# Two stages joined: edge products taken out a turn later, and the rows for the second aggregation made inside the first

### What is the reference?

```python
def _graph_conv(x, W, b, edge_src, edge_dst, edge_weight, num_nodes):
    support = x @ W
    msgs = support[edge_src] * edge_weight[:, None]
    agg = jax.ops.segment_sum(msgs, edge_dst, num_segments=num_nodes)
    return agg + b
h = _graph_conv(x, W1, b1, ...)      # 6250 x 128
h = jax.nn.relu(h)
out = _graph_conv(h, W2, b2, ...)    # 6250 x 256
...
y = mish(edge_features @ W_edge.T + b_edge)   # third part, 106250 x 256
```

### Which lines change?

The constants `PART = 90` and `BEHIND = 2` are new. In each iteration i of the first aggregation from the third on, ScalarE makes relu of 180 nodes of two iterations before, TensorE turns them, VectorE copies the rows and the DMA queue stores them; three such blocks follow behind the last addition. `stage_hidden` is gone. VectorE takes an edge product out of PSUM one turn later, behind the additions of the next turn, and ends its mish two turns later. The buffers of the group sums are three instead of two.

```diff
--- before.py
+++ after.py
@@ -52,6 +52,8 @@
 ZMAX = 20.0
 PIECE = 2
 SLACK = 2
+PART = 90
+BEHIND = 2
 SHARES = D
 NODE = D + 8
 DX = D + 16
@@ -72,6 +74,8 @@
     need = np.zeros((1, EG), np.float32)
     for (t, n), g in zip(PARTS, DUE):
         need[0, g:GROUPS] = (t + n) * P
+    for i in range(BEHIND, IT):
+        need[0, i * SLOTS:GROUPS] = np.maximum(need[0, i * SLOTS:GROUPS], (i + 1 - BEHIND) * 2 * PART)
     return need
 
 
@@ -140,7 +144,7 @@
         self.gb1 = sb("gb1_sb", [P, 1])
         dram = lambda name, shape, dt=FP32: nc.dram_tensor(name, shape, dt, kind="Internal").ap()
         self.t1 = dram("support_table", (NT * P, HID))
-        self.t2 = dram("hidden_table", (NT * P, HID))
+        self.t2 = dram("hidden_table", (IT * 2 * PART, HID))
         self.t3 = dram("node_table", (NT * P, D))
         self.mish_d = dram("edge_mish_table", (IT * MISH, P, CG, D))
         self.biased_d = dram("biased_nodes", (NT * P, D))
@@ -425,14 +429,19 @@
         edge = [sb(f"edge{r}", [P, KD, CG * P]) for r in range(MISH)]
         q = [sb(f"q{r}", [P, CG, D]) for r in range(MISH)]
         neg = [sb(f"neg{r}", [P, CG, D]) for r in range(MISH)]
-        ps = [pb(f"ps{n}", [P, W]) for n in range(2)]
+        ps = [pb(f"ps{n}", [P, W]) for n in range(3)]
         ps_z = [pb(f"pz{r}", [P, CG, D]) for r in range(2)]
         sums = c.sums
 
+        hid, rows = sb("hid", [P, 2 * PART]), sb("rows", [PART, 2, HID])
+        ps_t = pb("pt", [PART, 2, HID])
+        due, hid_ready, turned_ready, rows_ready, rows_out = sem("due"), sem("hid_ready"), sem("turned_ready"), sem("rows_ready"), sem("rows_out")
+        at_nodes = lambda m: bass.ds(m * (2 * PART), 2 * PART)
+
         gathered = [nc.alloc_semaphore(f"{name}_gathered{s}") for s in range(SLOTS)]
         hot_ready = [sem(f"hot_ready{half}") for half in range(2)]
-        ps_ready = [sem(f"ps_ready{n}") for n in range(2)]
-        ps_free = [sem(f"ps_free{n}") for n in range(2)]
+        ps_ready = [sem(f"ps_ready{n}") for n in range(3)]
+        ps_free = [sem(f"ps_free{n}") for n in range(3)]
         slot_free = sem("slot_free")
         own, act_own, neg_own = sem("own"), sem("act_own"), sem("neg_own")
         w_in, act_free = sem("w_in"), sem("act_free")
@@ -455,6 +464,10 @@
                 take(sp, neg_ready[r])
                 sp.dma_start(c.mish_d[bass.ds(i * MISH + r, 1)].rearrange("a p j d -> p (a j) d"), neg[r][:]).then_inc(neg_out[r], 16)
 
+            def store_rows(m):
+                take(sp, rows_ready)
+                sp.dma_start(c.t2[at_nodes(m), :].rearrange("(s p) d -> p s d", p=PART), rows[:]).then_inc(rows_out, 16)
+
             sp.dma_start(we[:], io["l_we"]).then_inc(w_in, 16)
             sp.dma_start(bias[:], io["l_be"]).then_inc(w_in, 16)
             for r in range(MISH):
@@ -462,15 +475,27 @@
             with sp.Fori(0, load_passes(sp)) as k:
                 for r in range(MISH):
                     load(0, r)
-                with sp.Fori(0, IT - 1) as i:
+                with sp.Fori(0, BEHIND + 1) as i:
                     for r in range(MISH):
                         load(i + 1, r)
                         store(i, r)
-                for r in range(MISH):
-                    store(IT - 1, r)
+                with sp.Fori(BEHIND + 1, IT - 1) as i:
+                    for r in range(MISH):
+                        load(i + 1, r)
+                        if r == 2:
+                            store_rows(i - (BEHIND + 1))
+                        store(i, r)
+                store(IT - 1, 0)
+                store(IT - 1, 1)
+                store_rows(IT - 2 - BEHIND)
+                store(IT - 1, 2)
+                store(IT - 1, 3)
+                for m in range(IT - 1 - BEHIND, IT):
+                    store_rows(m)
 
             for r in range(MISH):
                 sp.wait_ge(neg_out[r], 16)
+            sp.wait_ge(rows_out, 16)
 
         @block.gpsimd
         def _(pool):
@@ -504,12 +529,12 @@
                 dve.sem_inc(neg_ready[r], 1)
 
             def add(places, s):
-                take(dve, ps_ready[s % 2])
+                take(dve, ps_ready[s % 3])
                 dve.sem_inc(slot_free, 1)
                 here = sums[:, bass.ds(places[s], W)]
 
-                link(dve, nc.vector.tensor_tensor(here, here, ps[s % 2][:], ALU.add), own)
-                dve.sem_inc(ps_free[s % 2], 1)
+                link(dve, nc.vector.tensor_tensor(here, here, ps[s % 3][:], ALU.add), own)
+                dve.sem_inc(ps_free[s % 3], 1)
 
             def one_hots(i, half):
                 part_of = lambda a: a[:, bass.ds(i * (SLOTS * CG) + half * HALF_COLS, HALF_COLS)]
@@ -520,34 +545,47 @@
                                                           at_hot[half][:, 1, j:j + 1].to_broadcast([P, W]), ALU.is_equal, ALU.mult)
                 last.then_inc(hot_ready[half], 1)
 
-            def step(i):
+            def rows_of():
+                take(dve, turned_ready)
+                take(dve, rows_out, 16)
+                link(dve, nc.vector.tensor_copy(rows[:], ps_t[:]), own)
+                dve.sem_inc(rows_ready, 1)
+
+            def step(i, behind):
+                if behind:
+                    dve.sem_inc(due, 1)
                 places = places_of(nc, window, i, SLOTS)
                 for r in range(MISH):
                     for s in BEFORE[r]:
                         add(places, s)
-                    mish_begin(r)
+                    if behind and r == 3:
+                        rows_of()
                     if r % 2:
 
                         one_hots(i + 1, r // 2)
-                    mish_end((r - 1) % MISH)
+                    mish_begin((r - 1) % MISH)
+                    mish_end((r - 2) % MISH)
 
             def first():
                 places = places_of(nc, window, 0, SLOTS)
                 for n in range(2 * MISH):
-                    mish_begin(n % MISH)
                     if n < SLOTS:
                         add(places, n)
                     if n in (2, 5):
 
                         one_hots(1, n // 3)
-                    if n:
-                        mish_end((n - 1) % MISH)
-
+                    if n >= 1:
+                        mish_begin((n - 1) % MISH)
+                    if n >= 2:
+                        mish_end((n - 2) % MISH)
+
+            for n in range(3):
+                dve.sem_inc(ps_free[n], 1)
             for n in range(2):
-                dve.sem_inc(ps_free[n], 1)
                 dve.sem_inc(z_free[n], 1)
             for r in range(MISH):
                 dve.sem_inc(neg_out[r], 16)
+            dve.sem_inc(rows_out, 16)
             nc.vector.memset(ln2[:], LN2)
             nc.vector.tensor_copy(rel[:], c.dstrel[:])
             link(dve, nc.vector.tensor_copy(window[:], c.base[:]), own)
@@ -558,12 +596,22 @@
                 for half in range(2):
                     one_hots(0, half)
                 first()
-                with dve.Fori(1, IT - 1) as i:
-                    step(i)
+                for i in range(1, BEHIND):
+                    step(i, False)
+                with dve.Fori(BEHIND, IT - 1) as i:
+                    step(i, True)
                 places = places_of(nc, window, IT - 1, TAIL)
-                for s in range(TAIL):
-                    add(places, s)
-                mish_end(MISH - 1)
+                add(places, 0)
+                mish_begin(MISH - 1)
+                add(places, 1)
+                mish_end(MISH - 2)
+                add(places, 2)
+                add(places, 3)
+                for m in range(IT - 1 - BEHIND, IT):
+                    dve.sem_inc(due, 1)
+                    if m == IT - BEHIND:
+                        mish_end(MISH - 1)
+                    rows_of()
 
                 nc.vector.tensor_scalar(rel[:], rel[:], -float(W), None, ALU.add)
                 link(dve, nc.vector.tensor_scalar(window[:], window[:], float(W), float(NP), ALU.add, ALU.min), own)
@@ -572,11 +620,25 @@
         def _(act):
             act.wait_ge(act_free, 1)
             log_exp_table(act)
+
+            def factor(r):
+                take(act, z_ready[r])
+                mish_factor(act, q[r][:], ln2, act_own, q_ready[r])
+
+            def hidden(m):
+                take(act, due)
+                act.activation(hid[:], sums[:, at_nodes(m)], ACT.Relu, bias=c.gb1[:]).then_inc(hid_ready, 1)
+
             with act.Fori(0, load_passes(act)) as k:
-                with act.Fori(0, IT) as i:
+                for n in range((BEHIND + 1) * MISH - 1):
+                    factor(n % MISH)
+                with act.Fori(BEHIND, IT - 1) as i:
+                    hidden(i - BEHIND)
                     for r in range(MISH):
-                        take(act, z_ready[r])
-                        mish_factor(act, q[r][:], ln2, act_own, q_ready[r])
+                        factor((r - 1) % MISH)
+                factor(MISH - 1)
+                for m in range(IT - 1 - BEHIND, IT):
```

(41 more changed lines are left out.)

### Where does the old version spend its time?

One profiled execution on the slowest core, in us unless ns is written; L12 is line 12 of the kernel. 1 busy time (PEld: TensorE's weight loads), 2 busy tenths in 40 slices (PEclk: granted clock), 3 DMA queues, 4 the chain that ended last, 5 costly groups with the idle time before them and its releaser, 6 DMA issues. The chain is left out here.

```text
span 4291.0 us, 66785 instructions
## 1 busy us (share of the span) xinstructions
PE 3497.1 (81%) x17618; PEld 3100.1 (72%) x17618; DVE 2263.2 (53%) x6877; ACT 1890.4 (44%) x2892; POOL 2815.9 (66%) x2732
## 2 busy tenths in 40 slices
PE   4777777777656999999999978888888886759999
PEld 4666666666646888888888867777777776548887
DVE  6655555556553455545445445555555555862222
ACT  4555555555541333333333444444444443633333
POOL 3777777777757777766676147777777775354444
PEclk8888888788776999999999977777776776769999
DMA  5555555555552222222222036666666666244443
GB/s 173 191 176 181 177 176 179 176 176 185 175 172 67 65 67 70 68 63 69 65 64 67 28 134 193 201 196 200 197 200 202 198 198 193 92 140 96 97 97 62
DMA packets 273798, 592.60 MB, mean 138 GB/s; under 512 B 60558, under 2 KB 149329, under 8 KB 273486
## 3 DMA queue, kind: packets, MB, share of 16 engines
q1 hardware_dynamic: 152254, 331.48, 23.8%
q0 software_dynamic: 114784, 245.67, 20.8%
q10 hardware_dynamic: 6576, 13.36, 0.9%
HBM read 453.91 MB, written 138.23 MB: 138 GB/s over the span
## 5 line engine op out<-in xcount | busy, mean ns | idle before, releaser
L1601 POOL DMA_INDIRECT y_node<-node_table,src_sb x832 | 844.6, 1015 | 378.5 <-issue 378.5
L483 POOL DMA_INDIRECT conv_gath<-support_table,src_sb x832 | 868.1, 1043 | 265.1 <-issue 257.2
L1080 POOL DMA_INDIRECT x_gath<-hidden_table,src_sb x832 | 794.4, 955 | 367.7 <-issue 276.1
L1614 PE MATMUL y_pa<-y_hot,y_node 128*128 128x64 f32 x3328 | 553.8, 338 | 205.1 <-PEq L93 204.2
L1614 PEld LDWEIGHTS y_pa<-y_hot,y_node 128*128 128x128 f32 x3328 | 536.4, 251 | 226.9 <-issue 223.7
L601 PE MATMUL conv_pz<-conv_we,conv_edge 128*128 128x256 f32 x2240 | 623.4, 441 | 15.3 <-PEq L93 15.3
L601 PEld LDWEIGHTS conv_pz<-conv_we,conv_edge 128*128 128x128 f32 x2240 | 495.3, 227 | 97.8 <-issue 16.1
L592 PE MATMUL conv_ps<-conv_hot,conv_gath 128*128 128x64 f32 x1664 | 245.9, 306 | 296.8 <-PEq L93 296.8
L592 PEld LDWEIGHTS conv_ps<-conv_hot,conv_gath 128*128 128x128 f32 x1664 | 239.4, 221 | 325.6 <-issue 321.9
L1648 ACT ACTIVATE y_node<-y_node 128x1024 f32<-128x1024 f32 x208 | 219.1, 1054 | 436.4 <-ACTq L93 436.2
L1624 PE MATMUL y_pz<-y_we,y_edge 128*128 128x256 f32 x1104 | 369.3, 507 | 8.4 <-PEq L93 8.4
(11 more groups left out here) (249 smaller groups left out, 5768.7 us busy)
## 6 DMA issues: line engine op xcount, KB each, us to landing
conv_edge<-in_edge_t SPq DMA_DIRECT2D x140, 512.0 KB
edge_mish_table<-conv_neg SPq DMA_DIRECT2D x140, 512.0 KB, 3.2
y_neg<-edge_mish_table SPq DMA_DIRECT2D x139, 512.0 KB
y_edge<-in_edge_t SPq DMA_DIRECT2D x69, 512.0 KB
e_rows<-expert_rows SPq DMA_DIRECT2D x56, 272.0 KB, 3.4
conv_gath<-support_table,src_sb POOLq DMA_INDIRECT x832
x_gath<-hidden_table,src_sb POOLq DMA_INDIRECT x832
y_node<-node_table,src_sb POOLq DMA_INDIRECT x832, 3.6
```

What stands on the lines that cost most here:

```text
L483: pool.indirect_dma_start(gath[g % SLOTS][:, j, :], None, table[:, :], bass.IndirectOffsetOnAxis(ap=c.src[:, col:col + 1], axis=0),).then_ ...
L1080: pool.indirect_dma_start(gath[g % SLOTS][:, j, :], None, table[:, :], bass.IndirectOffsetOnAxis(ap=c.src[:, col:col + 1], axis=0),).then_ ...
L1601: pool.indirect_dma_start(node[g % SLOTS][:, j, :], None, c.t3[:, :], bass.IndirectOffsetOnAxis(ap=c.src[:, col:col + 1], axis=0),).then_i ...
L1614: last = pe.matmul(ps_a[s % RING][:, m, :], node[s][:, j, m * P:(m + 1) * P], hot[s % RING][:, j, :], start=j == 0, stop=j == CG - 1)
```

### What were the times without the change?

| | |
|---|---|
| time, median of 3 runs | 4295.25 us (4295.03 to 4298.1) |
| profiled execution, own time | 4293.18 us |
| profiled execution, span | 4291.0 us |
| busy share TensorE / VectorE / ScalarE / GpSimd | 81% / 53% / 44% / 66% |
| granted TensorE clock, mean | 0.836 |

### What happened to the run time?

New time over old: 1.003, so close to no change.

The changed kernel took 4305.41 us in the median of 10 runs (4296.12 to 4312.92), the kernel before 4293.74 us (4287.15 to 4298.1): 1.003 times as long, 95% interval 1.0019 to 1.004. The profiled execution took 4295.04 us (span 4293.3 us), so it belongs to the quickest; a second trace of the same kernel, among the experiments, has a span of 4302.9 us and shows more of what the median holds.

The account below looks back on a forecast made before the run. The prediction took GpSimd's gathers to bound the first aggregation. It summed 10.9 us won between the stages and 1 us from the aggregation to 12 us, giving 4283.5 us, with a range of 4274 to 4292 us.

Parts of the forecast that it names:

- the one on the first aggregation: First aggregation: taking edge products out a turn later, with the third PSUM buffer, can win 0 to 3 us.
- the work of the rows goes into slack: First aggregation: relu, transposes, copy and store per iteration fit the slack of ScalarE, TensorE and VectorE, and cost nothing.
- the 1 us won that stood in the sum: First aggregation: the gain from the aggregation itself, counted as 1 us of the 12 us total.
- GpSimd bounds the aggregation: First aggregation: 832 gathers and their issue take 1125 us; VectorE holds GpSimd up only 17 times, 7.9 us in all.
- the 1043 ns of a gather: First aggregation: the time of each of GpSimd's 832 gathers, with 257.2 us of issue between them.
- The gap between the stages: Last gather of the first aggregation to first of the next, 1229.9 to 1267.7 us before: 10.9 us won.
- The part behind the last addition: Last addition of the first aggregation to first gather of the second: 12.4 us in place of 23.3.
- a round is about 3.1 us: Behind the last addition: each of two further row blocks takes about 3.1 us with its copy, one after another.
- From the end of the last copy to the first gather: Before the second aggregation: took 4.0 us before (1263.7 to 1267.7) and should take the same.
- the first copy was done: Behind the last addition: the first of three row blocks has its copy done after about 2.2 us.
- The way to the other side: First aggregation: VectorE's turn exceeds GpSimd's 32.6 us, 33 iterations grow 0.7 us each, 23 us lost; chance of slower 0.08.
- The later stages: Stages behind the first aggregation and gap: they see the same work, 12 us earlier.

### Why was the prediction wrong?

The forecast was 4283.5 us, 12 us faster than before; the kernel became 11.7 us slower (4305.4 against 4293.7 us). The failed step is the one on the first aggregation: that taking the edge products out a turn later, with a third PSUM buffer, can win 0 to 3 us there, and that the work of the rows goes into slack and costs nothing. In place of the 1 us won that stood in the sum, the aggregation took 17.1 and 23.5 us longer in two traces (1140.3 and 1146.6 us from first to last gather, against 1123.1).

**The main cause is the start of the first aggregation.** In its first eight turns TensorE makes a product, then, in six of them, a group sum. The change has VectorE wait for that group sum before it takes out the product of the turn before. There are two PSUM buffers for products, so the next product can't start until then, and the two buffers work as one. In the changed kernel:

```profile
144.29 3.69 PE L663 MATMUL conv_pz<-conv_we,conv_edge 128*128 128x256 f32 x16 [2.62 <-PEq L97]
144.85 1.22 DVE L528 SCALAR_TENSOR_TENSOR conv_neg<-conv_q,conv_neg 128x1024 f32<-128x1024 f32 x1
147.82 1.00 PE L654 MATMUL conv_ps<-conv_hot,conv_gath 128*128 128x64 f32 x8
149.15 0.22 DVE L536 TENSOR_TENSOR sums_table<-sums_table,conv_ps 128x64 f32 x1 [3.08 <-DVEq L97]
149.92 1.22 DVE L522 TENSOR_TENSOR conv_neg<-conv_pz,conv_bias 128x1024 f32<-128x1024 f32 x1 [0.56 <-DVEq L97]
151.39 0.69 DVE L524 TENSOR_SCALAR conv_q<-conv_neg 128x1024 f32<-128x1024 f32 x1 [0.24 <-DVEq L97]
151.44 3.69 PE L663 MATMUL conv_pz<-conv_we,conv_edge 128*128 128x256 f32 x16 [2.62 <-PEq L97]
```

Product, group sum, addition, taking out, next product: one after another, 7.15 us a turn (144.29 to 151.44). With the two calls swapped, so that VectorE takes the product out ahead of the group sum, the products follow at once:

```profile
126.77 3.67 PE L663 MATMUL conv_pz<-conv_we,conv_edge 128*128 128x256 f32 x16
130.27 1.00 PE L654 MATMUL conv_ps<-conv_hot,conv_gath 128*128 128x64 f32 x8
131.11 3.67 PE L663 MATMUL conv_pz<-conv_we,conv_edge 128*128 128x256 f32 x16
```

That is 4.34 us a turn. Other turns are longer in both kernels; from the start of the first product to that of the seventh it took 53.0 us in this trace of the changed kernel, 60.7 us in its second trace, and 38.8 us with the calls swapped. Eight slow turns make VectorE late for the seventh group, and GpSimd, whose six slots are full, waits 10.8 us at the 49th gather in one trace and 16.0 + 4.0 us in the other. With the swap alone the kernel took 4285.2 us against 4303.8 us on the same chip, 18.6 us less: most of the 21.9 us between forecast and result, and enough to turn the loss into a gain (0.9986 of before). I had read the body of the loop, where a group sum comes ahead of the product and the later turn is harmless, and not the part in front of it, where the order is the other way round.

**The second cause is the pace.** That GpSimd bounds the aggregation was right, and VectorE's added work did stay in its slack: after the start, waits for VectorE were under 3 us. Yet the 24 gathers of an iteration took 32.67 and 32.72 us instead of 32.43, and from the 49th gather to the last the two traces took 8.8 and 7.4 us more than before. The forecast took the 1043 ns of a gather as its own. They hold about 0.1 us of standing still beside VectorE's long operations from SBUF to SBUF, for the shortest gathers take 0.94 us: when, with the start in order, the operation that ends a mish was left out, the mean gather fell from 1056 to 982 ns and the kernel from 4285.2 to 4230.0 us (one run, on another chip). How much is lost depends on where VectorE's operations fall between the gathers, and the change moves them. With the later turn and no rows inside, 24 gathers took 32.22 us, and 32.01 us with the start in order; the rows made in each iteration brought it back to 32.66 us. So the two halves pull in opposite ways, and with the start in order the kernel without the rows inside was the faster one (0.9943 of before, against 0.9986; two chips, and the 95% intervals, up to 0.9962 and from 0.9975, do not meet). That the difference lies in the gathers' own time is shown (878.8 against 859.5 us at equal idle time); why just these phases come about when the rows are added was not taken apart.

**The gap between the stages** was forecast to give 10.9 us and gave 15.7 and 16.5 us, by luck: one part fell short, and one that was not in the sum made up for it. The part behind the last addition gave less than forecast: 15.0 us from its end (1250.91 to 1265.94) instead of 12.4 us, against 23.3 before. The term at fault is "a round is about 3.1 us": the first of the two rounds (a block turned, copied and stored before the next) took 5.6 us (1252.76 to 1258.34). The queue of stores is in order, and the store of the first block stood behind the store of the last mish, whose operation VectorE ran only after that block's copy; it was issued at 1255.53, 2.4 us after the copy had ended. The second round took 2.5 us. From the end of the last copy to the first gather took 4.7 us instead of 4.0 us; the first copy was done 2.3 us after the addition, as forecast (2.2 us). What was not in the sum at all is the part ahead of it: from the start of the last gather to the last addition 6.8 us instead of 14.2 us, since the later turn and the third PSUM buffer leave less of VectorE's and TensorE's work behind the last gather. With these two and the rows in a stage of their own it was 6.3 us; with the rows inside and without these two it was 14.8 us.

**The way to the other side** that was named, VectorE's turn growing past GpSimd's 32.6 us, did not happen in the changed kernel; that the 4307 us named for it come close to the measured 4305.4 us is chance. It is what happens without the later turn and the third buffer: with the rows made inside and nothing else changed, VectorE let GpSimd wait 62 us in all, the pace was 34.12 us, and the kernel took 4335.6 us. The later turn with its third buffer is what makes room for the rows.

The later stages were forecast to see the same work, only earlier. In the single traces they took 4.0 and 6.4 us more with the changed kernel than in the one trace of before, and 0.4 to 12.1 us more with the others. The first aggregation and the gap by themselves give +7.0 us (second trace) and +1.5 us (first) of the 11.7 us; whether the rest lies in these stages or in runs with a still longer stall stays open. With the start swapped, the two stages of its one trace and the medians agree, 7.4 us less than before in both.

### What carries over to other kernels?

When a step is moved a turn later against others, walk through the prologue as well as the loop: with two buffers, an order in which the release of one waits for work queued behind the filling of the other makes them one. When an engine bounds a stage, its mean time per instruction is not a constant: compare it with its shortest instances, see what ran beside the long ones, and count what moves with a change. And test the two halves of a change apart and together; here the rows lost 43 us alone, the later turn lost nothing alone, and the two together looked like a loss because of eight turns at the start.

### What did the runs show of the hardware?

A gather by GpSimd stands still while some operations of VectorE run. Beside the in-place scalar_tensor_tensor of 128x1024 with both inputs in SBUF (1.22 us, the end of a mish) it grew from 0.94 us to as much as 1.76 us (2.0 and 2.1 us in two cases with a one-hot operation just ahead), beside the minimum of 128x1024 from SBUF to SBUF (a tensor_scalar, 0.69 us) to 1.46 us. What counts is where in the operation the gather begins: over all eight traces, gathers that began 0.3, 0.5, 0.6, 0.8 and 1.0 us into the scalar_tensor_tensor took 0.79, 0.58, 0.49, 0.28 and 0.08 us longer, as if they were held until its end, and 69 that began up to 0.12 us ahead of the minimum took no longer at all (those that began 0.2 to 0.45 us ahead of it took 0.06 to 0.32 us longer). That is how the same operations, moved against the gathers, cost more or less. Beside the bias addition and the group addition, that each read PSUM, and the copy of 90x256 from PSUM it stayed at 0.94 us. Beside the short one-hot operations (scalar_tensor_tensor of 128x64) it took 0.96 to 0.98 us on average. Summed over the timeline from 200 to 1215 us, the gathers that overlap the scalar_tensor_tensor (the minimum often runs directly ahead of it) took 62.5 us above 0.944 us each in the kernel before, 80.8 us in the changed one, and 62.9 us in the kernel with the later turn and the start in order; all other gathers together took 11.0, 3.3 and 3.3 us above it.

The Trainium skill's page "SBUF — State Buffer", section "Who interferes with whom", says that VectorE and GpSimd share one pair of SBUF ports, that tensor_scalar can take the whole pair, and that an operation with two SBUF inputs meets GpSimd's reads. By that rule, the trace agrees: those two operations hold the gathers up by up to 0.8 and 0.5 us where they run alone, the one-hot operations a little, and the ones with a PSUM input not at all. The same section infers that generating the descriptors of a transfer needs the write side of the pair, which a tensor_tensor with two SBUF inputs leaves free. If that holds for a scalar_tensor_tensor and for a gather too, the trace differs, for here it does hold gathers up. Which port a gather waits at, no run here shows.

The start shows what the granted clock can add. In the two traces of the changed kernel it was 0.85 and 0.72 of full over the same 70 us (full is the level of 2.4 GHz, half of it 1.2 GHz), and the fifth and sixth product, that took 3.69 us each in the first, took 6.63 and 6.71 us in the second:

```profile
147.80 6.63 PE L663 MATMUL conv_pz<-conv_we,conv_edge 128*128 128x256 f32 x16 [2.62 <-PEq L97]
154.28 1.00 PE L654 MATMUL conv_ps<-conv_hot,conv_gath 128*128 128x64 f32 x8
157.90 6.71 PE L663 MATMUL conv_pz<-conv_we,conv_edge 128*128 128x256 f32 x16 [2.62 <-PEq L97]
```

TensorE stood 2.62 us ahead of each of them in both traces. So the same serial start cost 10.8 us in one execution and 20.0 us in another, and 20.5 us at 0.73 in the trace of the kernel with the later turn and no rows inside. That may be part of the spread of 17 us between the runs of the changed kernel, but it isn't shown: only two of its executions have a trace, and the kernel before spreads over 11 us itself.
